# A layer with routed attention: the masks of the expanded queries are multiplied on VectorE instead of GpSimd

## The chip, the cores and the metric

One core of a Trainium2 chip runs the whole program. The metric is the time of one execution on the device in microseconds (us); the kernel before took 1858.13 us, the median of three runs (1858.03 to 1859.82). TensorE multiplies matrices into PSUM; VectorE, ScalarE and GpSimd work elementwise, and SP issues the transfers. Each engine runs its own list of instructions in order and waits on semaphores.

## What is computed

Eight sequences of 512 rows and 256 channels go through one layer: a modulated norm, attention with 8 heads of 32 channels, a gated sum, and a small second block. The attention is what matters here:

```python
qe = einsum('hbtd,hde->hbte', q, Wq_exp)    # each head's queries expanded to R = 6 slots of 32
ke = einsum('hbtd,hde->hbte', k, Wk_exp)
qe = qe * mask[..., None]; ke = ke * mask[..., None]
attn = softmax(einsum('rbqhd,rbkhd->rbhqk', qe, ke) / D ** 0.5)
o = einsum('rbhqk,rbkhd->rbqhd', attn, ve)   # per slot, then summed with the weights rw
```

Two of the six slots are shared by all rows. Of the other four (the routed ones), each row takes the best two of a softmax over a gate; the mask is 1 for these and 0 else. The kernel computes only the two chosen slots per row, as "first" and "second": the queries of all four routed slots lie on 4 x 32 = 128 partitions, and are multiplied once by the first choice's mask and once by the second choice's. A product of such masked queries with the unmasked keys, plus a product of the masks themselves that pushes unselected keys far down, gives the scores.

## The kernel before, in words

The work is a loop over batches in every engine (`iterations`): a preparation, the first batch, a loop of six turns for batches 1 to 6, the last batch and a tail. A turn has 8 heads `w` and 8 steps `j` in each, 64 steps (w, j). A step makes one tile of scores, 128 rows by 2 slots by 512 keys: even steps the shared slots, odd steps the routed ones. TensorE writes it into one of three PSUM tiles, VectorE takes the maximum of each row (L853), adds half of a mix (L814), and makes the bias of the exponential (L857); ScalarE then takes two exponentials with that bias (L621). So TensorE can be up to three tiles ahead.

Everything else is written beside these steps in a table, `BESIDE`: an entry such as ("qR", 3, 0) at (2, 2) tells TensorE to make, after that step's scores, the expanded queries of head 3 in one of two PSUM banks used in turn, and the engine named for that kind to take it at the same step of its own list. The last number says whether the product belongs to this batch (0), to the next (1) or to the one before (-1). `AT` is the transposed probabilities, `PV` the product with the values, `QS`/`KS` the shared expansions, `kR` the expanded keys, `q`, `k`, `v`, `g` and `hT` the projections and their input. A product waits until the bank's product before it has been taken (`taken`, `bank_before`). VectorE takes the kinds in `ON_DVE`, ScalarE the others.

For the masked queries of head h, three engines work in turn. TensorE makes them (L1047 to L1050), ScalarE copies them to `QR[:, a, 0, :]` (L599, recorded at L557), and GpSimd, in `mask_queries` (L501 to L508), waits for that copy and for the masks, writes the second choice's product to `QR[:, a, 1, :]` (L506) and the first choice's over the copy (L508). It does so between row tiles 1 and 2 of the mixing of the head before (for head 0, after tile 3). TensorE waits for both products at j == 1 of head h (L1093). The mixing on GpSimd, `mix_shared`, scales two shared slots (L495, twice) and adds them (L498), four times a head; VectorE adds the routed two (L814).

The masks are bf16 tiles `M`, even and odd heads apart, which SP loads from a transposed one-hot table as soon as TensorE is done with the masks of the head before last (`load_masks`, L390). For head 0 of the next batch that table (`oT`, taken at step (7, 3)) is made late in the batch. After step (7, 7) VectorE copies the counts `Z` (L955) and jumps back to the head of the loop.

Of the kernel before, what the change touches and what calls it, by code (L numbers as in the profile page):

```python
# [63 lines left out]
def mixing(w):  # L64
# [43 lines left out]
ON_DVE = ("g", "lg", "un", "PV", "ao", "ff")  # L108
# [60 lines left out]
def build(nc, x, wq, wk, wv, wq_exp, wk_exp, wgate, wg, wo, ffn_w_t, ffn_r_t, c_t, wmod, ident_in, gates, out):  # L169
    ctx = ExitStack()  # L170
    with ctx:
# [3 lines left out]
        def sem(name):  # L175
            return ctx.enter_context(nc.semaphore(name))
# [103 lines left out]
        q_masked = sem("q_masked")  # L280
# [186 lines left out]
        def _(pool):  # L467
# [9 lines left out]
            def body(i, kind):  # L477
# [23 lines left out]
                def mask_queries(rel, h):  # L501

                    a = h % 2
                    taken(pool, i, kind, ("qR", h, rel))
                    pool.wait_ge(masks_loaded[a], (i + rel) * (MASKS * H // 2) + MASKS * (h // 2 + 1))
                    nc.gpsimd.tensor_tensor(QR[:, a, 1, :], QR[:, a, 0, :], M[:, a, 1, :], ALU.mult).then_inc(q_masked, 1)  # L506
                    pool.wait_ge(q_masked, (i + rel) * (2 * H) + (2 * h + 1))
                    nc.gpsimd.tensor_tensor(QR[:, a, 0, :], QR[:, a, 0, :], M[:, a, 0, :], ALU.mult).then_inc(q_masked, 1)  # L508

                for w in range(H):  # L510
# [18 lines left out]
                    for t in range(QT):  # L529
                        if mixes:  # L530
                            mix_shared(back, h, t)
                        if prepares and t == (1 if w < H - 1 else 3):
                            mask_queries(rel, nxt)
# [8 lines left out]
        def _(act):  # L542
# [4 lines left out]
            def body(i, kind):  # L547
# [17 lines left out]
                for w in range(H):  # L565
                    for j in range(STEPS):
                        for item in beside(kind, w, j):
# [31 lines left out]
                            elif name == "qR":  # L599
                                take(item, QR[:, n % 2, 0, :])  # L600
                            elif name == "kR":
                                take(item, KR[:, n % 2, :])
                            elif name == "AT":
                                t = item[2]
                                take(item, AT[:, n % 2, :, P * t:P * (t + 1)],
                                     src=bank(kind, item)[:].rearrange("p (k q) -> p k q", k=QT))
# [29 lines left out]
        def _(dve):  # L636
# [69 lines left out]
            def body(i, kind):  # L706
# [139 lines left out]
                for w in range(H):  # L846
                    for j in range(STEPS):
# [25 lines left out]
                        for item in beside(kind, w, j):  # L873
                            name, n = item[0], item[1]
# [14 lines left out]
                            elif name == "un":  # L889
# [3 lines left out]
                                    -1.0, float(T), ALU.mult, ALU.add).then_inc(dve_took, 1)  # L893
                            elif name == "ao":
                                gated(item, 0)
                            elif name == "ff":
                                gated(item, 1)
# [66 lines left out]
        def _(pe):  # L964
# [15 lines left out]
            def body(i, kind):  # L980
# [100 lines left out]
                for w in range(H):  # L1081
                    for j in range(STEPS):
                        if scores_:
# [7 lines left out]
                            if j == 1:  # L1091

                                pe.wait_ge(q_masked, i * (2 * H) + (2 * w + 2))  # L1093
# [47 lines left out]
```

## Time and profile before

| what | value |
|---|---|
| median of 3 runs | 1858.13 us (1858.03 to 1859.82) |
| profiled execution: span from its first to its last instruction | 1856.9 us |
| the fastest run beside that span | 1.1 us longer |
| VectorE (DVE) busy | 1614.2 us, 87% |
| TensorE (PE) busy | 1450.2 us, 78% |
| ScalarE (ACT) busy | 1091.0 us, 59% |
| GpSimd (POOL) busy | 1088.5 us, 59% |

The profile has a time for the span alone; what lies around it is read from the runs. A group of instructions stands in one row: line, engine, operation, output and inputs, their shapes and how many; after the bar the busy time, the mean of one in ns, and the idle time of the engine just before them with what ended it. DVE is VectorE, ACT ScalarE, POOL GpSimd, PE TensorE. "issue" is time in which the engine waited for nothing that the profile shows. An instruction's recorded time can overlap the start of the next one on the same engine.

### The profile page before, as it was taken

What the parts mean: (1) busy time and instruction counts of PE and PEld (TensorE: products, weight loads), DVE (VectorE), ACT (ScalarE), POOL (GpSimd) and SP (SyncE); (2) the same over time, 40 slices, a digit from 0 to 9 for tenths busy, and PEclk for the clock granted to TensorE, in tenths of its full rate; (3) what the DMA queues carried; (4) which work ended last, traced back from release to release, by engine and by line L of the source; (5) the groups of instructions that cost most, each with busy time, mean ns of one, the idle gap of its engine ahead of it and who ended that gap; (6) DMA issues with size and microseconds to landing.
All of it is one profiled execution on the core that took longest, in us unless ns stands there. A gap on an engine that the chain in (4) does not pass through costs nothing. (4 is left out here: it accounts for less than half of the span.)

```text
span 1856.9 us, 22996 instructions
## 1 busy us (share of the span) xinstructions
PE 1450.2 (78%) x5128; PEld 755.7 (41%) x5128; DVE 1614.2 (87%) x2560; ACT 1091.0 (59%) x2810; POOL 1088.5 (59%) x1016
## 2 busy tenths in 40 slices
PE   5568867888688877888778886788868887788765
PEld 3234433444334443444334443354434444354423
DVE  3469997998799997999979998899879998899983
ACT  1257655666466664666556665666546666466650
POOL 1166655566566665756746665656647665675661
PEclk9689988999799998999889998899989998899986
DMA  6444433345234433434334442344432452343400
GB/s 158 85 86 85 81 71 77 76 93 107 59 63 84 101 75 74 88 59 109 75 66 88 80 103 58 78 81 86 97 73 56 79 118 57 71 97 70 91 16 14
DMA packets 108093, 147.83 MB, mean 80 GB/s; under 512 B 16713, under 2 KB 57801, under 8 KB 107985
## 3 DMA queue, kind: packets, MB, share of 16 engines
q1 hardware_dynamic: 107968, 146.80, 38.8%
q14 instruction: 93, 0.75, 0.1%
q8 instruction: 16, 0.26, 0.1%
q10 hardware_dynamic: 16, 0.02, 0.0%
HBM read 15.15 MB, written 4.21 MB: 10 GB/s over the span
## 5 line engine op out<-in xcount | busy, mean ns | idle before, releaser
L621 ACT ACTIVATE probs<-scores,bias 128x512 f32<-128x512 f32 x1024 | 696.1, 687 | 579.4 <-DVE bias L857 551.8
L853 DVE TENSOR_REDUCE nmax<-scores 128x2 f32<-128x1024 f32 x512 | 622.1, 1215 | 148.7 <-PE scores L966 99.0
L966 PE MATMUL scores<-KR,QR 128*128 128x512 f32 x1024 | 599.6, 670 | 158.9 <-ACT probs L621 102.6
L495 POOL TENSOR_SCALAR probs<-probs,coef 128x512 f32<-128x512 f32 x512 | 403.5, 800 | 161.1 <-DVE coef L809 161.1
L814 DVE SCALAR_TENSOR_TENSOR probs<-probs,coef 128x512 f32<-128x512 f32 x512 | 443.5, 866 | 7.2 <-POOL probs L498 7.0
L498 POOL TENSOR_TENSOR probs<-probs 128x512 f32<-128x512 f32 x256 | 379.4, 1482 | 21.4
L966 PEld LDWEIGHTS scores<-KR,QR 128*128 128x128 f32 x1024 | 200.3, 208 | 321.0 <-ACT probs L621 146.0
L857 DVE SCALAR_TENSOR_TENSOR bias<-nmax,Z 128x2 f32<-128x2 f32 x512 | 305.6, 597 | 0.4
L966 PE MATMUL aux<-ident,probs 128*128 128x128 f32 x1024 | 165.9, 287 | 73.7 <-ACT stage L557 18.7
L966 PE MATMUL scores<-pack 128*128 128x512 f32 x512 | 196.9, 467 | 28.7 <-ACT probs L621 15.5
L484 POOL TENSOR_TENSOR stage<-stage 128x512 fp32r<-128x512 f32 x64 | 85.1, 1339 | 227.2 <-ACT stage L557 227.2
L966 PE MATMUL scores<-M 128*128 128x512 bf16 x512 | 209.9, 410 | 0.0
L621 ACT ACTIVATION_READ_ACCUMULATOR probs<-scores,bias 128x1 f32 x1024 | 206.1, 201 | 0.0
L966 PEld LDWEIGHTS aux<-ident,probs 128*128 128x128 f32 x1024 | 125.6, 147 | 156.9 <-issue 104.7
L557 ACT ACTIVATE AT<-aux 128x512 f32<-128x512 f32 x256 | 153.8, 601 | 58.5 <-PE aux L966 40.3
L506 POOL TENSOR_TENSOR QR<-QR,M 128x512 f32<-128x512 f32 x64 | 82.0, 1281 | 169.9 <-DMA M<-ohT 112.7
L966 PE MATMUL aux<-AT,v 128*64 128x512 f32 x512 | 119.8, 611 | 0.8 <-ACT AT L557 0.8
L966 PEld LDWEIGHTS scores<-pack 128*128 128x128 f32 x512 | 87.3, 200 | 80.5 <-ACT probs L621 34.2
L966 PEld LDWEIGHTS scores<-M 128*128 128x128 bf16 x512 | 54.1, 106 | 143.9 <-issue 143.9
L508 POOL TENSOR_TENSOR QR<-QR,M 128x512 f32<-128x512 f32 x64 | 84.5, 1320 | 5.0
L484 POOL TENSOR_TENSOR qT<-qT 128x512 fp32r<-128x512 f32 x16 | 23.8, 1507 | 79.8 <-PE aux L966 79.8
L966 PE MATMUL aux<-Wv,hT 128*128 128x384 f32 (+1 forms) x256 | 62.9, 383 | 8.7 <-ACT QR L557 8.7
(138 smaller groups left out, 1390.5 us busy)
## 6 DMA issues: line engine op xcount, KB each, us to landing
pack<-stage SPq DMA_DIRECT2D x512, 128.0 KB, 3.8
M<-ohT SPq DMA_DIRECT2D x192, 128.0 KB
qkpack<-qT SPq DMA_DIRECT2D x128, 128.0 KB, 3.0
qkpack<-kT SPq DMA_DIRECT2D x128, 128.0 KB, 2.9
xn<-x SPq DMA_DIRECT2D x8, 512.0 KB, 3.7
xs<-x SPq DMA_DIRECT2D x8, 512.0 KB, 5.2
out<-xh SPq DMA_DIRECT2D x8, 512.0 KB, 4.2
gate<-gates SPq DMA_DIRECT2D x16, 128.0 KB, 4.2
```

Source lines behind the costliest of these rows:

```text
L484: nc.gpsimd.tensor_tensor(dst, dst.bitcast(F32), high.bitcast(F32), ALU.subtract).then_inc(sem_, 1)
L495: last = nc.gpsimd.tensor_scalar(e, e, coef[:, h % 2, t, s:s + 1], 1.0, ALU.mult, ALU.mult)
L498: nc.gpsimd.tensor_tensor(probs[:, h % 2, t, 0, :], probs[:, h % 2, t, 0, :], probs[:, h % 2, t, 1, :], ALU.add).then_inc(half_mixed, 1)
L506: nc.gpsimd.tensor_tensor(QR[:, a, 1, :], QR[:, a, 0, :], M[:, a, 1, :], ALU.mult).then_inc(q_masked, 1)
L508: nc.gpsimd.tensor_tensor(QR[:, a, 0, :], QR[:, a, 0, :], M[:, a, 0, :], ALU.mult).then_inc(q_masked, 1)
L557: return nc.scalar.activation(dst, src, func, **kw).then_inc(act_took, 1)
L621: e = nc.scalar.activation(probs[:, w % 2, t, s, :], tile[:, n, :], ACT.Exp, bias=bias[:, w % 2, t, s:s + 1], scale=SCALE, accum_out=den[: ...
L814: return nc.vector.scalar_tensor_tensor(acc, probs[:, h % 2, t, s, :], coef[:, h % 2, t, s:s + 1], acc, ALU.mult, ALU.add)
L853: top = mark(nc.vector.tensor_reduce(nmax[:, m % RING, :], tile[:], X, ALU.max, negate=True))
L857: nc.vector.scalar_tensor_tensor(bias[:, w % 2, t, s0:s0 + 2], nmax[:, m % RING, :], SCALE, Z[:, t * H + w, s0:s0 + 2], ALU.mult, ALU.min) ...
L966: return nc.tensor.matmul(out_, lhs, rhs, start=start, stop=stop, **kw)
```

## The change

`mask_queries`, its semaphore and ScalarE's copy are gone. The kind `qR` is taken by VectorE: at the step where it stands in the table VectorE waits for the masks of that head and for TensorE's product, and multiplies it out of PSUM by each of the two masks, straight into the two halves of `QR`. TensorE waits for that at j == 1. In the table `qR` stands later for all heads but head 7: heads 1, 2 and 3 at step 4 of the head before, heads 4 and 5 at step 3 as the last product there, head 6 at (5, 4), and head 0 of the next batch at (7, 7), the last step before the jump, instead of (7, 0) of the head before it.

```diff
-    (0, 0): [("AT", 6, 0, -1)], (0, 2): [("qR", 1, 0), ("v", 0, 0)], (0, 3): [("AT", 6, 1, -1)],
-    (0, 4): [("AT", 6, 2, -1)], (0, 6): [("AT", 6, 3, -1)], (0, 7): [("kR", 1, 0)],
+    (0, 0): [("AT", 6, 0, -1)], (0, 2): [("v", 0, 0)], (0, 3): [("AT", 6, 1, -1)],
+    (0, 4): [("AT", 6, 2, -1), ("qR", 1, 0)], (0, 6): [("AT", 6, 3, -1)], (0, 7): [("kR", 1, 0)],
...
-    (3, 2): [("KS", 2, 0)], (3, 3): [("qR", 4, 0), ("v", 3, 0), ("kR", 4, 0)], (3, 4): [("h2T", 0, -1)],
+    (3, 2): [("KS", 2, 0)], (3, 3): [("v", 3, 0), ("kR", 4, 0), ("qR", 4, 0)], (3, 4): [("h2T", 0, -1)],
...
-    (4, 0): [("AT", 2, 0, 0), ("qR", 5, 0)], (4, 1): [("AT", 2, 1, 0)], (4, 2): [("g", 2, 0), ("g", 3, 0)],
-    (4, 3): [("kR", 5, 0), ("AT", 2, 2, 0)], (4, 5): [("ff", 0, -1), ("AT", 2, 3, 0)], (4, 7): [("ff", 1, -1)],
+    (4, 0): [("AT", 2, 0, 0)], (4, 1): [("AT", 2, 1, 0)], (4, 2): [("g", 2, 0), ("g", 3, 0)],
+    (4, 3): [("kR", 5, 0), ("AT", 2, 2, 0), ("qR", 5, 0)], (4, 5): [("ff", 0, -1), ("AT", 2, 3, 0)], (4, 7): [("ff", 1, -1)],
...
-    (5, 3): [("qR", 6, 0), ("AT", 3, 2, 0), ("vl", 0)], (5, 4): [("kR", 6, 0), ("AT", 3, 3, 0)],
+    (5, 3): [("AT", 3, 2, 0), ("vl", 0)], (5, 4): [("kR", 6, 0), ("qR", 6, 0), ("AT", 3, 3, 0)],
...
-    (7, 0): [("AT", 5, 0, 0), ("qR", 0, 1)], (7, 1): [("QS", 0, 1), ("KS", 0, 1), ("AT", 5, 1, 0)],
+    (7, 0): [("AT", 5, 0, 0)], (7, 1): [("QS", 0, 1), ("KS", 0, 1), ("AT", 5, 1, 0)],
...
-    (7, 7): [("PV", 2, 0)],
+    (7, 7): [("PV", 2, 0), ("qR", 0, 1)],
...
-ON_DVE = ("g", "lg", "un", "PV", "ao", "ff")
+ON_DVE = ("g", "lg", "un", "PV", "ao", "ff", "qR")
...
-                def mask_queries(rel, h):
-
-                    a = h % 2
-                    taken(pool, i, kind, ("qR", h, rel))
-                    pool.wait_ge(masks_loaded[a], (i + rel) * (MASKS * H // 2) + MASKS * (h // 2 + 1))
-                    nc.gpsimd.tensor_tensor(QR[:, a, 1, :], QR[:, a, 0, :], M[:, a, 1, :], ALU.mult).then_inc(q_masked, 1)
-                    pool.wait_ge(q_masked, (i + rel) * (2 * H) + (2 * h + 1))
-                    nc.gpsimd.tensor_tensor(QR[:, a, 0, :], QR[:, a, 0, :], M[:, a, 0, :], ALU.mult).then_inc(q_masked, 1)
...
-                        if prepares and t == (1 if w < H - 1 else 3):
-                            mask_queries(rel, nxt)
...
-                            elif name == "qR":
-                                take(item, QR[:, n % 2, 0, :])
...
+                            elif name == "qR":
+                                a = n % 2
+                                dve.wait_ge(masks_loaded[a], b * (MASKS * H // 2) + MASKS * (n // 2 + 1))
+                                aux_is_full(dve, i, kind, item)
+                                nc.vector.tensor_tensor(QR[:, a, 0, :], bank(kind, item)[:], M[:, a, 0, :], ALU.mult)
+                                nc.vector.tensor_tensor(QR[:, a, 1, :], bank(kind, item)[:], M[:, a, 1, :],
+                                                        ALU.mult).then_inc(dve_took, 1)
...
-                                pe.wait_ge(q_masked, i * (2 * H) + (2 * w + 2))
+                                taken(pe, i, kind, ("qR", w, 0))
```

On VectorE, the end of the loop's turn: step (7, 7), from its row maximum to the jump back and the first maximum of the next batch. Line numbers are each kernel's own (L853 of before is L839 of after, L814 is L800, L857 is L843). Before:

```order
L853 TENSOR_REDUCE nmax<-scores 128x2
L716 REGISTER_ALU
L814 SCALAR_TENSOR_TENSOR probs<-probs,coef 128x512
L716 REGISTER_ALU
L857 SCALAR_TENSOR_TENSOR bias<-nmax,Z 128x2
L329 REGISTER_ALU
L877 SCALAR_TENSOR_TENSOR gT<-aux,gT 128x512
L955 COPY Z<-Zn 128x128
```

Now:

```order
L843 SCALAR_TENSOR_TENSOR bias<-nmax,Z 128x2
L328 REGISTER_ALU
L863 SCALAR_TENSOR_TENSOR gT<-aux,gT 128x512
L882 ISA
L328 REGISTER_ALU
L884 TENSOR_TENSOR QR<-aux,M 128x512
L885 TENSOR_TENSOR QR<-aux,M 128x512
L948 COPY Z<-Zn 128x128
L702 REGISTER_ALU
L344 REGISTER_ALU
L344 COMPARE_AND_BRANCH
L839 TENSOR_REDUCE nmax<-scores 128x2
```

The two products of head 0, and the wait for its masks, now stand between the update of gT and the copy of Z, ahead of the jump (L344).

On VectorE, in the loop, step (1, 4) and the start of (1, 5). Before:

```order
L853 TENSOR_REDUCE nmax<-scores 128x2
L839 ISA
L814 SCALAR_TENSOR_TENSOR probs<-probs,coef 128x512
L716 REGISTER_ALU
L857 SCALAR_TENSOR_TENSOR bias<-nmax,Z 128x2
L852 REGISTER_ALU
L853 TENSOR_REDUCE nmax<-scores 128x2
```

Now:

```order
L839 TENSOR_REDUCE nmax<-scores 128x2
L825 ISA
L800 SCALAR_TENSOR_TENSOR probs<-probs,coef 128x512
L702 REGISTER_ALU
L843 SCALAR_TENSOR_TENSOR bias<-nmax,Z 128x2
L882 REGISTER_ALU
L328 REGISTER_ALU
L884 TENSOR_TENSOR QR<-aux,M 128x512
L885 TENSOR_TENSOR QR<-aux,M 128x512
L838 REGISTER_ALU
L839 TENSOR_REDUCE nmax<-scores 128x2
```

The two products of head 2 stand behind the bias of the step and ahead of the next row maximum.

On GpSimd, the first head of the loop's turn: the mixing of four row tiles. Before:

```order
L498 TENSOR_TENSOR probs<-probs 128x512
L336 ISA
L505 ISA
L506 TENSOR_TENSOR QR<-QR,M 128x512
L507 ISA
L508 TENSOR_TENSOR QR<-QR,M 128x512
L495 TENSOR_SCALAR probs<-probs,coef 128x512 x2
L497 REGISTER_ALU
L498 TENSOR_TENSOR probs<-probs 128x512
```

Now:

```order
L497 TENSOR_TENSOR probs<-probs 128x512
L494 TENSOR_SCALAR probs<-probs,coef 128x512 x2
L496 REGISTER_ALU
L497 TENSOR_TENSOR probs<-probs 128x512
L494 TENSOR_SCALAR probs<-probs,coef 128x512 x2
```

The sum of row tile 1 is followed at once by the scaling of row tile 2.

## Rows read from the trace of the kernel before

**Rows 1.** The page: the span, and busy time by engine.
```profile
span 1856.9 us, 22996 instructions
...
PE 1450.2 (78%) x5128; PEld 755.7 (41%) x5128; DVE 1614.2 (87%) x2560; ACT 1091.0 (59%) x2810; POOL 1088.5 (59%) x1016
```

**Rows 2.** Waits: engine, line, for whom; total us, times, longest us.
```profile
ACT probs L621 <- DVE bias L857: 551.8, 369, 16.4
...
DVE nmax L853 <- PE scores L966: 99.0, 74, 16.4
...
DVE nmax L853 <- issue: 43.2, 5, 9.1
...
ACT AT L557 <- issue: 17.9, 5, 3.9
```

**Rows 3.** Groups of VectorE by form: busy us, mean ns, idle before.
```profile
L853 DVE TENSOR_REDUCE nmax<-scores 128x2 f32<-128x1024 f32 x512 | 622.1, 1215 | 148.7 <-PE scores L966 99.0 <-issue 43.2
L814 DVE SCALAR_TENSOR_TENSOR probs<-probs,coef 128x512 f32<-128x512 f32 x512 | 443.5, 866 | 7.2 <-POOL probs L498 7.0
L857 DVE SCALAR_TENSOR_TENSOR bias<-nmax,Z 128x2 f32<-128x2 f32 x512 | 305.6, 597 | 0.4
```

**Rows 4.** The instructions of tile nmax: ns min/median/max, first and last start us.
```profile
L853 DVE TENSOR_REDUCE nmax<-scores x512: 1203/1211/1226, 64.1 to 1794.4; 128x2 f32<-128x1024 f32 x171
L857 DVE SCALAR_TENSOR_TENSOR bias<-nmax,Z x512: 143/154/1237, 65.3 to 1796.2; 128x2 f32<-128x2 f32 x171
```

**Rows 5.** Timelines, VectorE and GpSimd: first and last of 46 long biases.
```profile
134.46 1.11 DVE L857 SCALAR_TENSOR_TENSOR bias<-nmax,Z 128x2 f32<-128x2 f32 x1
...
133.91 1.64 POOL L508 TENSOR_TENSOR QR<-QR,M 128x512 f32<-128x512 f32 x1
...
1744.13 1.12 DVE L857 SCALAR_TENSOR_TENSOR bias<-nmax,Z 128x2 f32<-128x2 f32 x1
...
1743.53 1.70 POOL L506 TENSOR_TENSOR QR<-QR,M 128x512 f32<-128x512 f32 x1
```

**Rows 6.** The instructions of tile gT on VectorE: ns min/median/max.
```profile
L877 DVE SCALAR_TENSOR_TENSOR gT<-aux,gT x32: 675/678/693, 168.4 to 1824.5; 128x512 f32<-128x512 f32 x32
```

**Rows 7.** Timeline of VectorE, 833 to 837 us: start us, us, instruction.
```profile
834.14 1.27 DVE L882 SCALAR_TENSOR_TENSOR gT<-gT,aux 128x512 f32<-128x512 f32 x2
835.33 1.21 DVE L853 TENSOR_REDUCE nmax<-scores 128x2 f32<-128x1024 f32 x1
```

**Rows 8.** Groups by form: what the change takes from GpSimd and ScalarE.
```profile
L508 POOL TENSOR_TENSOR QR<-QR,M 128x512 f32<-128x512 f32 x64 | 84.5, 1320 | 5.0
L506 POOL TENSOR_TENSOR QR<-QR,M 128x512 f32<-128x512 f32 x64 | 82.0, 1281 | 169.9 <-DMA M<-ohT 112.7 <-ACT QR L557 57.1
...
L557 ACT ACTIVATE QR<-aux 128x512 f32<-128x512 f32 x64 | 39.4, 616 | 4.5 <-PE aux L966 4.5
```

**Rows 9.** GpSimd's wait for masks; timelines at step (1, 4) of the fourth batch.
```profile
POOL QR L506 <- DMA M<-ohT: 112.7, 13, 20.6
...
764.64 1.16 POOL L506 TENSOR_TENSOR QR<-QR,M 128x512 f32<-128x512 f32 x1 [1.92 <-DMA M<-ohT]
...
761.51 1.23 DVE L857 SCALAR_TENSOR_TENSOR bias<-nmax,Z 128x2 f32<-128x2 f32 x1
```

**Rows 10.** Timelines at the second jump, VectorE and GpSimd, then the fourth.
```profile
718.23 0.22 DVE L955 COPY Z<-Zn 128x128 f32<-128x128 f32 x1
726.81 1.22 DVE L853 TENSOR_REDUCE nmax<-scores 128x2 f32<-128x1024 f32 x1 [8.36 <-issue]
...
721.51 1.15 POOL L506 TENSOR_TENSOR QR<-QR,M 128x512 f32<-128x512 f32 x1 [11.95 <-DMA M<-ohT]
...
1156.22 0.22 DVE L955 COPY Z<-Zn 128x128 f32<-128x128 f32 x1
...
1158.55 1.15 POOL L506 TENSOR_TENSOR QR<-QR,M 128x512 f32<-128x512 f32 x1 [11.80 <-DMA M<-ohT]
```

**Rows 11.** Timeline of VectorE at the start of the second batch, without a jump.
```profile
289.60 1.23 DVE L853 TENSOR_REDUCE nmax<-scores 128x2 f32<-128x1024 f32 x1 [7.50 <-PE scores L966]
```

More of the change, by code:

```diff
@@ L279, in build @@
         qk_low = sem("qk_low")
-        q_masked = sem("q_masked")
         qk_packed = [sem("qk_packed_even"), sem("qk_packed_odd")]
@@ L873, in body @@
                         for item in beside(kind, w, j):
-                            name, n = item[0], item[1]
+                            name, n, b = item[0], item[1], i + item[-1]
                             if name == "PV":
```

4 rows, old and new, of the table BESIDE are left out of this document.

## Prediction

> **What bounds the kernel now.** The page first. VectorE is busy 87% of the span, TensorE 78% by ends that are modelled [rows 1], ScalarE and GpSimd well below. The waits agree: ScalarE's largest wait, 551.8 us, is for VectorE's bias, while VectorE itself idles before its row maximum 99.0 us for TensorE's scores and 43.2 us, in five pieces, for nothing that the profile shows [rows 2]. These five are the jumps back to the head of the loop over batches, 8.6 us each. Between them VectorE has few and short gaps, so work added to it inside a turn is paid nearly in full, and relief for ScalarE or GpSimd counts only where VectorE waited for them.
>
> VectorE's own groups show a second thing. The bias writes 2 elements per partition and takes 597 ns in the mean [rows 3], but its median is 154 ns and its longest 1237 ns [rows 4]: a part of them stands still. The timelines say beside what. A bias that begins while a GpSimd product of two tensors runs takes 1.11 us [rows 5]; the median, 0.15, is one that does not. I went through all 512 against GpSimd's list: 48 begin inside one of the two products that the change removes, and 46 of these are long.
>
> **The change part by part.**
>
> *Added: 128 products on VectorE, two per head.* The trace has no product of PSUM and a bf16 mask; nearest is the update of gT (PSUM and SBUF in, 128x512), 675 to 693 ns over 32 of them, whatever GpSimd does beside it [rows 6]. The recorded time overlaps the next instruction's: two of these take 1.27 us, and the next starts 1.19 us after the first [rows 7]. I take 1.22 us for a pair; 1.19 is one end, two full durations (1.36) the other. 56 of the 64 pairs lie inside a batch, for heads 1 to 7: 56 x 1.22 = **+68 us**, all on the bounding engine. The Trainium skill (VectorE: DVE Perf Modes, "The TRN2 errata") prices a PSUM-sourced VectorE instruction at 120 cycles plus one per element at 0.96 GHz, an estimate of 658 ns here and 1.32 us for two; the sum below would then be 6 us larger. The measured start-to-start time decides.
>
> *Removed: GpSimd's 128 products,* 82.0 + 84.5 us of its time [rows 8]. GpSimd is not the bound, so that is worth nothing by itself. What is worth something is the standing still they cause: 46 x (1.11 - 0.15) = **-44 us**. Lower end: GpSimd's remaining products, now close behind one another, fall on the same biases, and only 20 us is saved; upper end: the new VectorE work opens gaps in which GpSimd finishes unseen, 80 us. The mix update on VectorE also stretches beside GpSimd (866 ns in the mean [rows 3]); the product beside it is rarely one of these two, so it stays in the range.
>
> *Removed: ScalarE's copy,* 39.4 us in 64 pieces [rows 8]. ScalarE idles 551.8 us for the bias already: **0**. If VectorE ran ahead, the cover would be gone, and then up to 39 us would count; it does not.
>
> *Moved: the expansion on TensorE.* Same 64 matmuls, about two steps later. Its PSUM bank is now given back by VectorE after the bias of that step instead of by ScalarE before its exponentials. TensorE is up to three score tiles ahead, so it stops at the next product in the same bank and keeps fewer tiles in hand; taken at **0**, with a rival below. SP's queue keeps its order; its packing of head 7 waits for head 5's expansion, which is now the last product of step (4,3), two products later than what it waited for there. GpSimd's queue loses the two products that stood between the mixing of row tiles 1 and 2, and moves nothing else.
>
> *The new wait: VectorE waits for the masks.* For head 2 of a batch they come about when VectorE reaches step (1,4): in the fourth batch GpSimd got them at 764.64 while VectorE ended that bias at 762.74, 1.9 us earlier [rows 9]. Over the seven batches after the first this makes 0.9, 1.9, 0.4 and 1.8 us, the other three nothing: **+5 us** (0 to 10). In the first batch the wait would be longer, but there VectorE idles for TensorE soon after. For the other heads GpSimd, which asked at much the same steps, did not wait: its 13 waits for masks [rows 9] are the eight of head 0 and five of head 2.
>
> *Head 0 of the next batch* is the exception. Its masks land last in the batch. Before, VectorE copied Z at 718.23, jumped back, and stood 8.36 us; GpSimd meanwhile got the masks at 721.51 and multiplied [rows 10]. Now the wait and the pair stand ahead of the jump (the order shows them before the Z copy), and behind the waiting VectorE are the copy, the jump and the whole next batch: the copy starts at 721.51 + 1.22 = 722.73, that is 4.5 us later, and the 8.4 us follow it. Of the five jumps this one is the largest and 3.6 us the smallest (Z at 1156.22, masks at 1158.55) [rows 10]; together **+21 us**, their pairs included. That the stall follows in full is my choice, from VectorE's own rows; the bounds come with a rival. The Trainium skill (Runtime: NRT & Kernel Launch, "Instruction fetch mechanics") says that a taken branch out of the resident pages stops the engine until the target is fetched, which the 43.2 us in five pieces agree with, and by which the stall cannot begin before the jump.
>
> At the three batch starts without a jump VectorE idles anyway until the first routed scores, 7.50 us at the second batch [rows 11]. GpSimd's pair takes 2 x 1.15 us there as in [rows 10], VectorE's half of that: 3 x -1 = **-3 us**, or 0 if scores are late for another reason.
>
> Sum: 68 - 44 + 5 + 21 - 3 = **+47 us**. The profiled span is 1856.9; the median of the runs is 1858.1, 1.2 above, taken to stay. **1905 us.**
>
> **The rivals.**
>
> *TensorE loses its lead* (0.10). VectorE's 74 waits for scores average 1.34 us [rows 2]. One more such wait in every second of the 56 heads is +37 us: 1942. For it: steps such as (5,4), where three products now follow in one step and the third needs the bank of the first. Against: the table before has such steps too, (3, 0) among them, and VectorE's waits stay at that mean.
>
> *The jump hides part of the wait* (0.12). ScalarE's stall at the same jumps is 3.6 us (17.9 in five) [rows 2]. If VectorE's later jump, with the masks landed, costs that too, 5 x 5.0 = 25 us return: 1880. Against: it is VectorE's own stall, 8.4 to 9.1 us at all five jumps, in turns in which ScalarE's was shorter.
>
> *Much less standing still* (0.05). All biases together lose 512 x (597 - 150) ns = 229 us; 185 of this is beside other GpSimd work. GpSimd's and VectorE's turns are locked to each other: one product waits through the mix update, then catches the bias. If the pair per head breaks this rhythm, more goes. From 47 us more, a quarter of the 185, the change is no loss; at half it gives 1905 - 92 = 1813, faster. Against: one insertion per head in eight steps, after which they can lock again.
>
> *The port is lost to VectorE for all of GpSimd's time* (0.02). Then the two products cost VectorE their whole 166.5 us, not 44: 1905 - 122 = 1783. The Trainium skill (SBUF — State Buffer, "Who interferes with whom") says that GpSimd and a VectorE instruction with two SBUF inputs exclude each other for a whole instruction, and that one with a single SBUF input does not take part. The trace bears out the block itself, and the gT rows the exemption, but VectorE's row maximum takes 1203 to 1226 ns in all 512 places [rows 4], 622.1 us [rows 3] in which GpSimd's work costs nothing.
>
> *The new products are not as cheap* (0.05). If they stretch as the mix update does, 866 ns in place of about 680, that is 128 x 0.19 = 24 us: 1929. The gT rows speak against it.
>
> **How the numbers follow.** The forecast gets 0.66. The bounds of the stalls alone (20 to 80 us saved) give 1869 to 1929, the jump's rival 1880, the dear products 1929, the dear pair 8 us more than the sum; the ends hardly come together, so the range is **1872 to 1933**. TensorE's lost lead lies outside where it costs over 28 us, some 0.06 of its 0.10. The two port rivals (0.07) lie outside too, and are the chance of faster. Within 0.2% (3.7 us, about what a measurement of this kernel can tell from no change) I put 0.03, out of the forecast's 0.66: the stalls would have to fall by twice what I take. Slower gets 0.90.
>
> **What would show it.** In the profile after: two new VectorE groups of 64 at 0.66 to 0.70 us; the bias's mean down from 597 to about 510 ns; VectorE's busy time up by 64 x 1.22 - 44 = 34 us; the five stalls still about 8 us, now after a product of QR that itself waited about 3 us for the masks; ScalarE with 64 fewer copies and a longer wait for the bias. A bias mean under 400 ns, or the long stalls down to 4 us, would prove the sum wrong in its parts; VectorE's waits for TensorE above 130 us would prove the first rival.

## The result, and the profile after

The changed kernel takes 1878.14 us, the median of four runs (1877.52 to 1884.69), against 1858.08 for four runs of the kernel before: a ratio of 1.011 [1.0091, 1.0128], or 20 us slower. The direction was the forecast one; the size was less than half of the +47 us. The profiled execution has a span of 1876.5 us and took 1878.32, so the span grew by 19.6 us against [rows 1].

The page of the changed kernel: span and busy time.

```profile
span 1876.5 us, 22764 instructions
...
PE 1473.8 (79%) x5128; PEld 766.7 (41%) x5128; DVE 1602.6 (85%) x2688; ACT 1058.6 (56%) x2746; POOL 916.1 (49%) x888
```

VectorE got 128 more instructions and is busy 11.6 us *less* than in [rows 1]; the forecast was 34 us more. So the rest of its span, in which it idles, grew by 19.6 + 11.6 = 31.2 us, where the forecast has 47 - 34 = 13. Both halves of the sum are off, and in opposite directions. VectorE's groups show the first half (busy us, mean ns, idle before; L839, L800, L843 answer to [rows 3]):

```profile
L839 DVE TENSOR_REDUCE nmax<-scores 128x2 f32<-128x1024 f32 x512 | 622.3, 1215 | 119.0 <-PE scores L959 70.6 <-issue 40.2 <-DVEq L952 0.6
L800 DVE SCALAR_TENSOR_TENSOR probs<-probs,coef 128x512 f32<-128x512 f32 x512 | 421.8, 824 | 7.2 <-POOL probs L497 7.1
L843 DVE SCALAR_TENSOR_TENSOR bias<-nmax,Z 128x2 f32<-128x2 f32 x512 | 233.8, 457 | 0.4
L884 DVE TENSOR_TENSOR QR<-aux,M 128x512 f32<-128x512 f32 x64 | 43.6, 681 | 33.3 <-DMA M<-ohT 33.2
L885 DVE TENSOR_TENSOR QR<-aux,M 128x512 f32<-128x512 f32 x64 | 43.2, 675 | 0.0
```

The new products cost what was foreseen. The bias lost 71.8 us and the mix update 21.7, together 93.5, where 44 stood in the sum. Of the biases over 0.5 us, 152 began beside GpSimd's mixing sums before and 128 do now, and the 46 beside the removed products are gone: the change freed more than those it was counted for. The row maximum kept its 622 us. The waits show the second half (total us, times, longest us):

```profile
ACT probs L607 <- DVE bias L843: 561.8, 359, 22.0
...
DVE nmax L839 <- PE scores L959: 70.6, 77, 3.0
DVE gT L863 <- PE aux L959: 41.6, 27, 8.1
DVE nmax L839 <- issue: 40.2, 5, 8.3
DVE QR L884 <- DMA M<-ohT: 33.2, 10, 13.2
```

Against [rows 2] the wait for scores fell by 28.4 us and the jumps' stalls by 3.0; the wait for masks is new (33.2, of which 13.2 stand at the end of the preparation and 5.8 in the first batch), and the wait of gT's update for the product with the values rose from 14.0 us, in this group of the kernel before, to 41.6. These four make +29.4 of the 31.2. Of the scores' wait, 27.8 us stood before at the first routed maximum of the three batches that start without a jump, and 3.8 stand there now; elsewhere it hardly changed.

```profile
L877 DVE SCALAR_TENSOR_TENSOR gT<-aux,gT 128x512 f32<-128x512 f32 x32 | 21.8, 682 | 14.0 <-PE aux L966 14.0
```

**The jump.** VectorE's timeline at the second jump of the changed kernel (start us, us, instruction, the wait before it) answers to [rows 10]:

```profile
723.01 0.69 DVE L884 TENSOR_TENSOR QR<-aux,M 128x512 f32<-128x512 f32 x1 [0.83 <-DMA M<-ohT]
723.62 0.68 DVE L885 TENSOR_TENSOR QR<-aux,M 128x512 f32<-128x512 f32 x1
724.22 0.22 DVE L948 COPY Z<-Zn 128x128 f32<-128x128 f32 x1
732.42 1.23 DVE L839 TENSOR_REDUCE nmax<-scores 128x2 f32<-128x1024 f32 x1 [7.99 <-issue]
```

The stall follows the pair in full, 7.99 us, as forecast. The wait for the masks in front of it is 0.83 us and not three, in part since gT's update, which stands ahead, now waits 0.99 us itself. From row maximum to row maximum, the last head before each of the five jumps, jump included, grew by 2.9, 3.9, 3.7, 3.4 and 3.7 us.

**The starts without a jump.** Before, the routed maximum of the second batch came at 289.60 after 7.50 us of waiting [rows 11]. TensorE's timelines say why; the kernel before:

```profile
284.93 2.07 PE L966 MATMUL scores<-KR,QR 128*128 128x512 f32 x2 [4.39 <-POOL QR L508]
```

The changed kernel, TensorE:

```profile
280.49 1.12 PE L959 MATMUL scores<-KR,QR 128*128 128x512 f32 x2 [1.30 <-DVE QR L885]
```

And the windows of the two stretches, that of before first (us, busy us and instructions of each engine, granted clock, DMA share, GB/s):

```profile
284.80:290.00 5.20, 5.07 (x8) 2.37 (x9) 0.41 (x1) 0.00 (x0) 1.13 (x1) 0.50 0.68 147
```

```profile
280.40:284.00 3.60, 3.51 (x11) 1.97 (x12) 3.02 (x4) 1.29 (x4) 0.00 (x0) 1.00 0.34 72
```

TensorE had stood 4.39 us for GpSimd's pair, and the same matmuls then ran at a granted clock of 0.50 (1.2 GHz); now it stands 1.30 us and keeps 1.00 (2.4 GHz). At the start of the last batch the clock changes likewise (0.60 and 1.00), and at that of the first it does not: TensorE stands 13.23 us there before and 12.08 now, and the clock behind that is 0.50 both times. The windows of the first and the last start before, then now:

```profile
77.30:82.00 4.70, 4.70 (x7) 2.08 (x8) 0.05 (x1) 0.00 (x0) 1.14 (x1) 0.50 0.67 150
1603.70:1608.00 4.30, 4.30 (x8) 2.16 (x9) 0.46 (x1) 1.44 (x4) 1.17 (x1) 0.60 0.39 87
```

```profile
73.10:77.90 4.80, 4.75 (x7) 2.13 (x8) 1.59 (x4) 1.45 (x4) 0.00 (x0) 0.50 0.53 120
1625.90:1629.00 3.10, 3.10 (x12) 1.69 (x11) 2.60 (x4) 1.77 (x4) 0.00 (x0) 1.00 0.37 78
```

The three starts gave back 4.5, 4.3 and 3.2 us, 12 where 3 were forecast. But 3.6 of the first 4.5 stand ahead of the pair and of its wait, in the preparation, as an instruction of VectorE there shows, before and now:

```profile
60.44 0.19 DVE L891 TENSOR_SCALAR unmasked<-aux 128x32 f32<-128x32 f32 x1
```

```profile
56.87 0.19 DVE L877 TENSOR_SCALAR unmasked<-aux 128x32 f32<-128x32 f32 x1
```

In the profiles of the ten runs below it starts between 57.2 and 61.6 us, whichever engine masks head 0. So these 3.6 us count as spread between executions, and some 8 us are left for the change.

### The profile page after: what moved, and what is told of

Same layout as the page of the kernel before. It is cut to its first block and busy times, and to the rows that moved or that the text cites. A ratio compares the mean times of both kernels' runs of the same rounds, so it can differ in the third digit from the quotient of the medians.

```text
span 1876.5 us, 22764 instructions
## 1 busy us (share of the span) xinstructions
PE 1473.8 (79%) x5128; PEld 766.7 (41%) x5128; DVE 1602.6 (85%) x2688; ACT 1058.6 (56%) x2746; POOL 916.1 (49%) x888
## 5 line engine op out<-in xcount | busy, mean ns | idle before, releaser
L607 ACT ACTIVATE probs<-scores,bias 128x512 f32<-128x512 f32 x1024 | 695.3, 687 | 594.1 <-DVE bias L843 561.8
L839 DVE TENSOR_REDUCE nmax<-scores 128x2 f32<-128x1024 f32 x512 | 622.3, 1215 | 119.0 <-PE scores L959 70.6
L959 PE MATMUL scores<-KR,QR 128*128 128x512 f32 x1024 | 615.8, 687 | 130.1 <-ACT probs L607 95.2
L800 DVE SCALAR_TENSOR_TENSOR probs<-probs,coef 128x512 f32<-128x512 f32 x512 | 421.8, 824 | 7.2 <-POOL probs L497 7.1
L497 POOL TENSOR_TENSOR probs<-probs 128x512 f32<-128x512 f32 x256 | 371.0, 1449 | 21.3
L959 PEld LDWEIGHTS scores<-KR,QR 128*128 128x128 f32 x1024 | 210.0, 217 | 296.7 <-issue 134.9
L959 PE MATMUL aux<-ident,probs 128*128 128x128 f32 x1024 | 172.3, 295 | 127.0 <-DVE QR L885 33.9
L843 DVE SCALAR_TENSOR_TENSOR bias<-nmax,Z 128x2 f32<-128x2 f32 x512 | 233.8, 457 | 0.4
L959 PE MATMUL scores<-pack 128*128 128x512 f32 x512 | 198.4, 470 | 24.6 <-DMA pack<-stage 13.2
L959 PEld LDWEIGHTS aux<-ident,probs 128*128 128x128 f32 x1024 | 129.4, 150 | 213.9 <-issue 151.5
L884 DVE TENSOR_TENSOR QR<-aux,M 128x512 f32<-128x512 f32 x64 | 43.6, 681 | 33.3 <-DMA M<-ohT 33.2
L959 PEld LDWEIGHTS aux<-AT,v 128*64 128x64 f32 x512 | 35.0, 139 | 89.2 <-issue 85.6
L474 POOL TENSOR_TENSOR rstd<-veps,halfneg 128x4 f32<-128x4 f32 x16 | 16.3, 1018 | 106.9 <-DVE veps L719 106.9
```

Of the source, the lines that this page charges most:

```text
L474: nc.gpsimd.tensor_tensor(rstd[:], veps[:], halfneg[:], ALU.pow).then_inc(rstd_ready[k], 1)
L497: nc.gpsimd.tensor_tensor(probs[:, h % 2, t, 0, :], probs[:, h % 2, t, 0, :], probs[:, h % 2, t, 1, :], ALU.add).then_inc(half_mixed, 1)
L607: e = nc.scalar.activation(probs[:, w % 2, t, s, :], tile[:, n, :], ACT.Exp, bias=bias[:, w % 2, t, s:s + 1], scale=SCALE, accum_out=den[: ...
L800: return nc.vector.scalar_tensor_tensor(acc, probs[:, h % 2, t, s, :], coef[:, h % 2, t, s:s + 1], acc, ALU.mult, ALU.add)
L839: top = mark(nc.vector.tensor_reduce(nmax[:, m % RING, :], tile[:], X, ALU.max, negate=True))
L843: nc.vector.scalar_tensor_tensor(bias[:, w % 2, t, s0:s0 + 2], nmax[:, m % RING, :], SCALE, Z[:, t * H + w, s0:s0 + 2], ALU.mult, ALU.min) ...
```

## The experiments

Two theories of the missing 27 us. **Rhythm:** VectorE and GpSimd run locked, a mixing sum of two tensors always beside a bias; the pair on VectorE breaks the lock where it stands, so its price and the gain from GpSimd's products cannot be added as if each were alone. **Places:** the terms do add, and the difference lies in where waits stand (masks, PSUM banks, jumps). Ratios are to the kernel before on the same chip, whose medians there were 1858.9 to 1860.0 us.

**1. GpSimd's products put back.** The changed kernel, in which GpSimd multiplies the masked queries of heads 1 to 7 by their masks once more; the result is the same.

```diff
+                def mask_again(h):
...
+                    nc.gpsimd.tensor_tensor(QR[:, a, 1, :], QR[:, a, 1, :], M[:, a, 1, :], ALU.mult).then_inc(q_masked, 1)
+                    nc.gpsimd.tensor_tensor(QR[:, a, 0, :], QR[:, a, 0, :], M[:, a, 0, :], ALU.mult).then_inc(q_masked, 1)
...
+                        if prepares and w < H - 1 and t == 1:
+                            mask_again(nxt)
```

> The changed kernel, in which GpSimd multiplies the finished masked queries of heads 1 to 7 by the same masks once more, in place and at its old point between row tiles 1 and 2 (masks are 0 or 1, so nothing changes in value): 112 products of the removed form are back, VectorE's stay. The bias and mix groups of VectorE fell by 71.8 and 21.7 us with the change, 94 together, where 44 were forecast. If taking GpSimd's products away did all of that, both groups come back to their old sums (306 and 444 us) and the time is 1878 + 7/8 of 94, some 1960. If VectorE's new work between the steps did the rest by breaking the rhythm, only the forecast part comes back: bias about 272 us, time 1878 + 7/8 of 44, some 1917. If the standing still does not reach the end at all, 1878.

1937.87 us, ratio 1.0444 [1.038, 1.0508]: 60 us over the changed kernel.

```profile
L811 DVE SCALAR_TENSOR_TENSOR probs<-probs,coef 128x512 f32<-128x512 f32 x512 | 439.6, 859 | 8.0 <-POOL probs L498 7.8
L854 DVE SCALAR_TENSOR_TENSOR bias<-nmax,Z 128x2 f32<-128x2 f32 x512 | 294.0, 574 | 0.4
```

The two groups rise to 733.6 us, by 78 against the changed kernel's 655.6. Beside VectorE's pair GpSimd's products are worth nearly twice the 44 us. The time lies halfway between the two that were expected (1917 and 1960): the wait of gT's update falls by 16.1 us against the changed kernel and that for masks by 2.9, and 78 less these two is 59.

```profile
DVE gT L874 <- PE aux L970: 25.5, 22, 8.4
```

**2. GpSimd's products left out of the kernel before.** ScalarE's copy stays; TensorE waits for the masks itself and reads the unmasked queries for both choices, so the masking of the queries is not computed.

```diff
-                                pe.wait_ge(q_masked, i * (2 * H) + (2 * w + 2))
-                                taken(pe, i, kind, ("kR", w, 0))
+                                pe.wait_ge(masks_loaded[a], i * (MASKS * H // 2) + MASKS * (w // 2 + 1))
+                                taken(pe, i, kind, ("qR" if w == 7 else "kR", w, 0))
...
-                                    mm(dst, QR[:, a, n, q], KR[:, a, :], True, False)
+                                    mm(dst, QR[:, a, 0, q], KR[:, a, :], True, False)
```

> The kernel before without GpSimd's two products per head: the queries are left unmasked (TensorE reads ScalarE's copy for both choices), VectorE's list is as before. It is the removal alone. If it does all of the 94 us: bias 234 us, mix 422 us, time 1858 - 94, some 1764. If only the 46 long biases go: bias 261 us, time 1858 - 44 = 1814. Rival, TensorE or the mask transfers bind as soon as VectorE has less to do: VectorE's waits for scores rise by what the stalls lose, and the time stays above 1835.

1804.78 us, 0.9713 [0.9675, 0.9751].

```profile
L803 DVE SCALAR_TENSOR_TENSOR probs<-probs,coef 128x512 f32<-128x512 f32 x512 | 434.3, 848 | 6.6 <-POOL probs L498 6.4
L846 DVE SCALAR_TENSOR_TENSOR bias<-nmax,Z 128x2 f32<-128x2 f32 x512 | 274.0, 535 | 0.4
```

Without VectorE's pair the two groups fall by 40.8 us (749.2 to 708.4), close to the 44 of the sum, and the biases beside mixing sums *rise* from 152 to 166: GpSimd's remaining sums partly fall on the same biases, which the prediction had as its lower end. The time falls by more than the groups, since TensorE no longer waits for GpSimd's pair of head 0 either: at the three starts without a jump the first routed maximum waits 18.9 us in all, 27.8 before. With runs 1 and 2 the change stands as a square (run 1 puts back seven heads of eight; the upper row has ScalarE's copy and the earlier slots, which run 3 prices at nothing):

| | GpSimd's products there | not there |
|---|---|---|
| no pair on VectorE | 1858.1 us; bias and mix 749.2 | 1804.8; 708.4 |
| pair on VectorE | 1937.9; 733.6 | 1878.1; 655.6 |

In the two groups the removal alone gives 40.8 us, the pair alone 15.6, and both 93.5: 37 more than the two by themselves. The steps right behind a pair show where. Behind the pairs of heads 1, 2, 4, 5 and 6, that is at (0, 5), (1, 5), (3, 4), (4, 4) and (5, 5), the five times eight biases are over 0.5 us in 20 places in the kernel before, in 36 with neither products nor pair (run 2), in 38 with both (run 1), and in 2 with the pair alone, the changed kernel. These five steps make 36.6 of the 52.8 us by which the two groups of run 2 and of the changed kernel differ. Behind the pairs of heads 3 and 7 the bias is short in both.

In the time the removal is worth 53 us without the pair and 60 with it (44 forecast), the pair with its waits +80 beside the products and +73 without them (68 + 5 + 21 - 3 = 91 forecast). So there the two interact by 6.5 us and not by 37, less than the 12 us by which run 1's interval reaches to either side. Of the rest, 16 us are waited away for gT's product and 3 for masks, and some 9 stand at the starts, which the removal alone frees as well. In the time, each of the two prices is off by 9 to 18 us.

**3. The move alone.** The kernel before with the changed table and nothing else.

```diff
-    (4, 3): [("kR", 5, 0), ("AT", 2, 2, 0)], (4, 5): [("ff", 0, -1), ("AT", 2, 3, 0)], (4, 7): [("ff", 1, -1)],
...
+    (4, 3): [("kR", 5, 0), ("AT", 2, 2, 0), ("qR", 5, 0)], (4, 5): [("ff", 0, -1), ("AT", 2, 3, 0)], (4, 7): [("ff", 1, -1)],
...
-    (7, 7): [("PV", 2, 0)],
+    (7, 7): [("PV", 2, 0), ("qR", 0, 1)],
```

> The kernel before with the changed table alone: the expansion stands at the later steps, ScalarE still copies and GpSimd still multiplies. My sum put this move at 0: 1858, within 4 us. Rival: the move itself makes TensorE late for the values' products (VectorE's wait at the gT update rose from 14.0 to 41.6 us with the change): then that wait is here too and the time is some 1858 + 25 = 1883, or, for head 0 at step (7, 7), ScalarE's copy waits for nothing and only GpSimd's late products delay the batch starts by under 1 us each.

1861.32 us, 1.0011 [0.9989, 1.0034]: the move costs nothing that can be measured, and the wait of gT's update is 14.9 us in it. So the rise to 41.6 needs VectorE as the taker, not the later slot alone. Head 2's entry is not part of the move: it stands at (1, 4) in all three kernels, although the text on the change counts it among the later ones.

**4. Head 0 as before.** Head 0 of each next batch goes back to (7, 0), ScalarE and GpSimd; the other seven stay on VectorE.

```diff
-    (7, 0): [("AT", 5, 0, 0)], (7, 1): [("QS", 0, 1), ("KS", 0, 1), ("AT", 5, 1, 0)],
+    (7, 0): [("AT", 5, 0, 0), ("qR", 0, 1)], (7, 1): [("QS", 0, 1), ("KS", 0, 1), ("AT", 5, 1, 0)],
...
-    (7, 7): [("PV", 2, 0), ("qR", 0, 1)],
+    (7, 7): [("PV", 2, 0)],
```

> The changed kernel with head 0 alone as before: ScalarE copies its queries at (7, 0) and GpSimd multiplies them, VectorE keeps heads 1 to 7. By the starts of the batches in the two traces, the change cost 17.6 us in the last heads before the five jumps and in them, and gave back 12 us at the three starts without a jump. Both should go: 1878 - 17.6 + 12 = 1872. By my sum (21 lost at the jumps, 3 gained at the others) it would be 1878 - 18 = 1860. If head 0 does not matter for the time: 1878.

1869.78 us, 1.0065 [1.0045, 1.0085]: 8 us under the changed kernel, where the prediction's own terms for head 0 (21 - 3) said 18. By the measured places they are 17.6 at the jumps less 12 at the starts, 6, or 9 without the preparation's 3.6 us, and this run gives 8.

**5 and 6. Two other slots.** Head 2's expansion at (1, 6), where its masks are there, and head 6's as the first product of (5, 3), so that no step makes three products. Run 5 is this in the changed kernel, run 6 in run 4's.

```diff
-    (1, 4): [("v", 1, 0), ("qR", 2, 0)], (1, 5): [("kR", 2, 0), ("AT", 7, 3, -1)], (1, 7): [("PV", 3, -1)],
+    (1, 4): [("v", 1, 0)], (1, 5): [("kR", 2, 0), ("AT", 7, 3, -1)], (1, 6): [("qR", 2, 0)], (1, 7): [("PV", 3, -1)],
...
-    (5, 3): [("AT", 3, 2, 0), ("vl", 0)], (5, 4): [("kR", 6, 0), ("qR", 6, 0), ("AT", 3, 3, 0)],
+    (5, 3): [("qR", 6, 0), ("AT", 3, 2, 0), ("vl", 0)], (5, 4): [("kR", 6, 0), ("AT", 3, 3, 0)],
```

> The changed kernel with two entries of the table elsewhere: head 2's expansion at (1, 6), behind the kR and AT products of (1, 5), instead of (1, 4), and head 6's first at (5, 3), as before the change, instead of second at (5, 4). In the changed kernel VectorE waits 1.6 us at the gT update of (1, 7) and 1.9 us at (5, 5) in nearly every batch, because the bank of the products ahead is still held by these two expansions; with them it waits up to 1.4 us for head 2's masks. If these waits reach the end, some 3.5 us x 7 batches go: 1878 - 25 = 1853. If VectorE's wait only moves to its next score tile, 1878 stays. VectorE's wait at the gT update should fall from 41.6 to under 20 us in either case.

> Head 0 back on ScalarE and GpSimd, and the two entries moved, together. If both gains stand beside each other: 1870 - 25 = 1845, faster than the kernel before by 0.7%. If the waits at the gT update are made up elsewhere, 1870.

1901.75 us, 1.0235 [1.021, 1.026], and 1880.71, 1.0121 [1.0099, 1.0144]: slower by 24 and 11 us than without the move. That misses both outcomes that were expected, a gain of 25 us or none; and to put head 0 back is worth 21 us here, where run 4 gave 8. gT's wait fell, but to 29.9 us; the wait for masks rose to 38.9. Counted head by head, head 1 gained 12 us and head 5 lost 22. The next two runs take the slots apart.

**7 and 8. One slot each.** Run 7 has head 2 at (1, 6) alone, run 8 head 6 first at (5, 3) alone: the first and the second changed line of the diff of run 5.

> The changed kernel with head 2's expansion at (1, 6) instead of (1, 4), head 6's left where the change put it. It tells apart where the 23 us of the kernel with both moved come from. Theory by place: counted head by head in the two traces, head 1 lost 17 us against the kernel before with the pair at (1, 4) and 5 us with it at (1, 6), since VectorE waits less there for the masks and for PSUM banks; so this gives 1878 - 12 = 1866. Rival, the rhythm: with the pair gone from (1, 4) head 1's biases at the next step catch GpSimd's sums again (7 more long ones, 7 us), and the rest is the whole program set differently against GpSimd; then it is 1885 or more.

> The changed kernel with head 6's expansion as the first product of (5, 3), head 2's left at (1, 4). Theory by place: head 5 lost 8 us against the kernel before with the pair at (5, 4) and 30 us at (5, 3), where VectorE waits for masks that are not there yet (1.93 us in one turn); so 1878 + 22 = 1900, although three products no longer share a step and TensorE's wait for a bank is gone. Rival: the 23 us of both belonged to head 2's slot, and this one gives 1878 or less.

1875.84 us, 1.0092 [1.0068, 1.0115], and 1904.53, 1.0235 [1.0216, 1.0255]. Run 8 is where the loss is, as the theory by place had it (1900): VectorE waits there 18 times for masks, 49.7 us, in place of 10 times and 33.2, and its two groups are 10.4 us longer (666.0).

```profile
DVE QR L884 <- DMA M<-ohT: 49.7, 18, 12.5
```

Run 7 gains only 2 us where 12 were expected, which the intervals do not tell from nothing; the rhythm's 1885 did not come either. gT's wait falls by 10.8 us (to 30.8), but the bias rises by 9.1 (to 242.9). The timelines show the exchange, VectorE and GpSimd at (1, 4) and (1, 5) of the fourth batch. The changed kernel:

```profile
767.96 1.22 DVE L843 SCALAR_TENSOR_TENSOR bias<-nmax,Z 128x2 f32<-128x2 f32 x1
769.11 0.68 DVE L884 TENSOR_TENSOR QR<-aux,M 128x512 f32<-128x512 f32 x1
769.71 0.67 DVE L885 TENSOR_TENSOR QR<-aux,M 128x512 f32<-128x512 f32 x1
770.31 1.21 DVE L839 TENSOR_REDUCE nmax<-scores 128x2 f32<-128x1024 f32 x1
771.44 0.97 DVE L800 SCALAR_TENSOR_TENSOR probs<-probs,coef 128x512 f32<-128x512 f32 x1
772.34 0.15 DVE L843 SCALAR_TENSOR_TENSOR bias<-nmax,Z 128x2 f32<-128x2 f32 x1
772.41 1.21 DVE L839 TENSOR_REDUCE nmax<-scores 128x2 f32<-128x1024 f32 x1
...
767.58 1.59 POOL L497 TENSOR_TENSOR probs<-probs 128x512 f32<-128x512 f32 x1
769.15 1.35 POOL L494 TENSOR_SCALAR probs<-probs,coef 128x512 f32<-128x512 f32 x2
770.59 1.28 POOL L497 TENSOR_TENSOR probs<-probs 128x512 f32<-128x512 f32 x1
771.85 1.79 POOL L494 TENSOR_SCALAR probs<-probs,coef 128x512 f32<-128x512 f32 x2
```

Run 7, the same steps without the pair:

```profile
765.52 1.23 DVE L843 SCALAR_TENSOR_TENSOR bias<-nmax,Z 128x2 f32<-128x2 f32 x1
766.67 1.21 DVE L839 TENSOR_REDUCE nmax<-scores 128x2 f32<-128x1024 f32 x1
...
768.53 1.22 DVE L843 SCALAR_TENSOR_TENSOR bias<-nmax,Z 128x2 f32<-128x2 f32 x1
769.68 1.21 DVE L839 TENSOR_REDUCE nmax<-scores 128x2 f32<-128x1024 f32 x1
...
765.14 1.59 POOL L497 TENSOR_TENSOR probs<-probs 128x512 f32<-128x512 f32 x1
766.71 1.35 POOL L494 TENSOR_SCALAR probs<-probs,coef 128x512 f32<-128x512 f32 x2
768.15 1.58 POOL L497 TENSOR_TENSOR probs<-probs 128x512 f32<-128x512 f32 x1
```

In run 7 the two engines go round in the same time: the step is 769.68 - 766.67 = 3.01 us, a sum follows a sum after 768.15 - 765.14 = 3.01, and every bias falls into a sum. In the changed kernel the pair keeps VectorE 1.20 us (769.11 to 770.31) while GpSimd scales; the next sum then runs beside the row maximum, which does not mind, and the bias takes 0.15. That step is 2.10 us instead of 3.01: of the pair's 1.20 us, 0.91 comes back at once. In the last six batches the bias of (1, 5) is short in the changed kernel and long in run 7.

**9. No step with a wait.** Head 2 at (1, 6) and head 6 at (5, 6), behind the products of hT.

```diff
-    (5, 3): [("AT", 3, 2, 0), ("vl", 0)], (5, 4): [("kR", 6, 0), ("qR", 6, 0), ("AT", 3, 3, 0)],
-    (5, 5): [("PV", 1, 0), ("hT", 0, 1)], (5, 6): [("hT", 1, 1)], (5, 7): [("q", 0, 1)],
+    (5, 3): [("AT", 3, 2, 0), ("vl", 0)], (5, 4): [("kR", 6, 0), ("AT", 3, 3, 0)],
+    (5, 5): [("PV", 1, 0), ("hT", 0, 1)], (5, 6): [("hT", 1, 1), ("qR", 6, 0)], (5, 7): [("q", 0, 1)],
```

> The changed kernel with head 2's expansion at (1, 6) and head 6's at (5, 6), behind both products of hT. Theory by place: no wait for masks at either slot, and the wait for PV at (5, 5), which held TensorE because head 6's expansion had the bank, is gone (27 waits, 41.6 us in the changed kernel, of which head 5 has some 8): 1866 - 8 = 1858, level with the kernel before. Rival, the rhythm: what the pair gives is that it stands between two mixing sums of GpSimd; moved to j = 6, where the sums are done, it breaks nothing, the sum of the bias and mix groups rises from 656 toward 680, and the time is 1880 or more.

1869.34 us, 1.0045 [1.0024, 1.0065]: between the two. gT's wait falls to 23.1 us, 18.5 less than in the changed kernel; the bias rises to 250.3 and the mix to 428.4, 23.1 more together, with 143 biases beside mixing sums instead of 128. Both effects are there at once: a slot costs its waits, and what it gives back hangs on its place in the rhythm.

**10. Run 9 with head 0 as before** (the diff of run 4 on run 9).

> The last kernel with head 0 of each next batch back on ScalarE and GpSimd at (7, 0). Putting head 0 back gave 8 us in the changed kernel (1869.8) where the sum said 18. Theory by place: 1858 - 8 = 1850, 0.4% below the kernel before. Rival, the rhythm: 1872 or more.

1853.11 us, 0.9957 [0.9938, 0.9976]: 7 us under the kernel before, a small gain, but clear of 1. The groups and waits of VectorE:

```profile
L898 DVE TENSOR_TENSOR QR<-aux,M 128x512 f32<-128x512 f32 x56 | 38.1, 680 | 0.1
```

```profile
DVE nmax L853 <- PE scores L973: 104.4, 65, 16.1
...
DVE gT L877 <- PE aux L973: 18.8, 14, 8.6
```

VectorE waits for no mask any more (0.1 us before 56 pairs). The 104.4 us for scores, 57.4 in run 9, hold the waits at the three starts again (29.0) and two of the five stalls at the jumps, 7.4 us each, which the profile puts to the scores here. Why putting head 0 back gives 16 us here, 21 in run 6 and 8 in run 4 is not settled. In run 4 VectorE still waits 15.6 us for masks and 40.3 for gT's product; and its nine executions reach from 1865.0 to 1876.8 us, with the profiled one the fastest, 13 us under the changed kernel's.

## Why the prediction was right in sign and wrong in size

*Right.* VectorE bounds, and the pair is paid there: 681 and 675 ns, 1.20 us from start to start. ScalarE's copy was worth nothing by ScalarE's wait for the bias, which went from 551.8 [rows 2] to 561.8; no run takes the copy away alone. The move itself costs nothing (run 3). The stall follows the pair at the jumps, 40.2 us in five; these heads grew by 17.6 us in all, forecast 21. The wait for head 2's masks in the batches after the first was 1.4 us in one of them, not 5 in four. The time lies inside the range, near its lower end, but by luck: the two largest errors, 50 and 28 us, run against each other.

*The step that failed* is "Removed: GpSimd's 128 products", the term 46 x (1.11 - 0.15) = -44 us. It was counted in the rhythm of the kernel before, one removed product for one long bias, with VectorE's pair added beside it as plain time. Run 2 shows that the count is nearly right without the pair (40.8 us in the two groups). With the pair the same two groups fall by 93.5, outside the 20 to 80 that the prediction allowed, since the pair moves the following mixing sum from the bias to the row maximum; run 7 shows this in one step, and the counts behind the pairs, 36 long biases in run 2 and 2 now, for five of the seven heads inside a batch. The prediction had it as a rival of 0.05, "much less standing still". In the groups this came at the rival's first size: 50 us more, over a quarter of its 185, by which the change was to be no loss. Its doubt, that the engines can lock again, was true as well (128 biases still stand beside mixing sums), so its 1813 did not come; and its "no loss" did not, because of the waits that follow.

*Two terms beside it were mis-sized.* The three starts without a jump gave back 12 us and not 3. Of these 3.6 are spread in the preparation; at the starts of the second and the last batch, which gave 4.3 and 3.2 us, the prediction took GpSimd's slower pair into account, but not that TensorE's matmuls behind it ran at the lower clock. And the move, "taken at 0", costs 28 us of new waiting for the product with the values, now that the bank ahead of it is given back by VectorE. The rival that TensorE would lose its lead put this at the scores, whose wait fell at the starts (99.0 to 70.6 us in all) and stayed elsewhere. At (5, 5) it reads so in the changed kernel, TensorE and VectorE:

```profile
1100.69 3.65 PE L959 MATMUL aux<-AT,v 128*64 128x512 f32 x16 [1.19 <-DVE QR L885]
...
1104.39 0.69 DVE L863 SCALAR_TENSOR_TENSOR gT<-aux,gT 128x512 f32<-128x512 f32 x1 [1.90 <-PE aux L959]
```

The product with the values cannot begin until VectorE has taken head 6's expansion, and VectorE, next in its own list, waits for that product. Run 7 takes one such slot away and run 9 two, and the wait falls to 30.8 and 23.1 us.

*The balance.* Of the 27 us between 47 and 20, the two groups fell by 50 more than forecast and the starts gave 9 more (with the preparation's 3.6), the jumps took 3 less, the masks of head 2 some 4 less; against that stand 28 us of gT's waits. That makes 38 and not 27: the other 11 us were not taken apart, since a wait of one kind often stands where one of another kind stood before.

## What to carry to other kernels

Before pricing an instruction that is added to one of two engines that hold each other up, look whether they go round in step: if the period of one equals that of the other, as 3.01 us here, an insertion of 1.2 us can cost 0.3 at its place, and a removal can free about its count (41 us for 44 here) or nearly twice that (78). Price removal and insertion together, at the place where they stand, and test them as a square of four kernels. Then choose slots by both: masks there, bank free, and a two-tensor sum of GpSimd that the insertion pushes off the short instruction; here two slots moved, with head 0 left as it was, turned +1.1% into -0.4%.

## What the runs showed of the hardware

Two instructions of VectorE and GpSimd can hold each other up. Beside GpSimd's sum of two tensors a bias takes 1.22 us (the mean of 152 in the kernel before) in place of 0.15. GpSimd's scaling of one tensor holds VectorE up as well, for a shorter time, as at 100 us in the changed kernel:

```profile
100.68 1.79 POOL L494 TENSOR_SCALAR probs<-probs,coef 128x512 f32<-128x512 f32 x2
100.74 1.17 DVE L800 SCALAR_TENSOR_TENSOR probs<-probs,coef 128x512 f32<-128x512 f32 x1 [0.83 <-POOL probs L497]
```

The mix update begins 0.06 us after the scaling and takes 1.17 us; 240 mix updates that no GpSimd instruction overlaps take 0.74 in the mean. The two scalings take 1.79 us together, and 1.35 at 769.15 above, beside VectorE's pair, whose 128 products, with one input in PSUM, take 670 to 692 ns whatever GpSimd does beside them. Mix updates that begin 0.5 us or more into a scaling have a median of 0.74 again. The bias beside the scaling at 772.34 takes 0.15, as 70 of 80 do in the kernel before; all 70 begin 0.48 us or more into the scaling. The Trainium skill (SBUF — State Buffer, "Who interferes with whom") lets a VectorE instruction with two SBUF inputs contend with a GpSimd instruction that reads SBUF. The trace agrees, for the sum and for the scaling: 1.22 us in place of 0.15, and 1.17 in place of 0.74.

A wait can cost more than its length through TensorE's clock: at the start of the second batch 4.39 us of standing were followed by 5.2 us at 0.50 of full speed (1.2 GHz), and 1.30 us of standing by 3.6 us at 1.00 (2.4 GHz).
